# Graph attention and a mixture of experts on one core: the second block of maxima behind the group's first score tile

## What was changed

Of the blocks that belong to a group, only the first is issued ahead of the score tiles; the second, where there is one, is issued behind the first score tile. Groups with g = 1, 2, 3, 4, 7 and 8 have two blocks; g = 5 and g = 6 have one, and their order stays. Where no score tiles follow, in the last step, the second block is issued at once. The order of blocks among themselves and every wait stay as they are, and VectorE's, ScalarE's and GpSimd's programs too.

```diff
-                        def max_blocks():
-                            for b in blocks if other else ():
+                        def max_blocks(some):
+                            for b in some if other else ():
                                 if b == 0 and ahead + u == 2:
                                     beyond = nxt != parity
                                     pe.wait_ge(q_in, 32 * (PAIRS * (c + 1) + 1) if beyond else 32 * (PAIRS * c + pair + 2))
                                 max_block(other[0], other[2], other[3], b)
 
-                        if g != 6:
-                            max_blocks()
+                        at_once = blocks[:0] if g == 6 else blocks[:1]
+                        max_blocks(at_once)
                         scored = the_step(u + (g + 1) // NG)
                         for i in range(GROUPS[(g + 1) % NG]) if scored else ():
                             score(scored[0], scored[1], scored[2], scored[3], (g + 1) % NG, i)
-                            if g == 6 and i == 1:
-                                max_blocks()
+                            if i == (1 if g == 6 else 0):
+                                max_blocks(blocks[len(at_once):])
+                        if not scored:
+                            max_blocks(blocks[len(at_once):])
                         for i in range(GROUPS[g - 1]):
                             weigh(s, u, h, g - 1, i)
```

## The computation

```python
x = x + gnn(layernorm(x), adj, Wks, Wqs, Wvs, Wo)
x = x + ffn(layernorm(x)[None], gw1, gb1, gw2, gb2, we1, be1, we2, be2)[0]

def gnn(nodes, adj, Wks, Wqs, Wvs, Wo):
    keys, queries, values = (einsum('nj,hjk->hnk', nodes, W) for W in (Wks, Wqs, Wvs))
    atts = einsum('hqk,hmk->hqm', queries, keys) / 64 ** 0.5
    atts = atts - 1e16 * (1.0 - maximum(adj, eye))[None]
    return einsum('hqm,hmk,hko->qo', softmax(atts), values, Wo)
```

## The kernel as it stood

| | |
|---|---|
| median of 3 runs | 2328.52 us (2327.7 to 2329.0) |
| profiled execution, own time | 2328.55 us |
| profiled execution, span | 2326.2 us |
| granted TensorE clock, mean | 0.953 |

### Profiler output for the unedited kernel

One profiled execution on the slowest core, in us unless ns is written; L12 is line 12 of the kernel. 1 busy time (PEld: TensorE's weight loads), 2 busy tenths in 40 slices (PEclk: granted clock), 3 DMA queues, 4 the chain that ended last, 5 costly groups with the idle time before them and its releaser, 6 DMA issues. The chain is left out here.

```text
span 2326.2 us, 60003 instructions
## 1 busy us (share of the span) xinstructions
PE 2089.8 (90%) x23629; PEld 1712.3 (74%) x23630; DVE 1898.4 (82%) x4418; ACT 1738.0 (75%) x2519; POOL 866.8 (37%) x981
## 2 busy tenths in 40 slices
PE   3959999999999999999999999999999996417993
PEld 2636888888888888888788888888888875316882
DVE  4638999999999999999999999999999973573444
ACT  3447989889898989898898989989898880403551
POOL 3002343434343434344443434443434340006771
PEclk9978999999999999999999999999999997558997
DMA  5772333333333333434343333333333219625666
GB/s 147 181 212 69 98 98 98 95 102 99 97 94 103 91 105 90 108 86 110 86 112 85 106 91 108 88 102 95 103 94 86 47 33 215 166 96 124 150 149 214
DMA packets 269121, 257.90 MB, mean 111 GB/s; under 512 B 162625, under 2 KB 229953, under 8 KB 268097
## 3 DMA queue, kind: packets, MB, share of 16 engines
q1 hardware_dynamic: 253552, 219.35, 36.5%
q0 software_dynamic: 6528, 17.83, 2.6%
q10 hardware_dynamic: 8784, 17.17, 2.0%
HBM read 142.71 MB, written 37.90 MB: 78 GB/s over the span
## 5 line engine op out<-in xcount | busy, mean ns | idle before, releaser
L675 ACT ACTIVATE prob<-scores 128x768 f32<-128x768 f32 (+1 forms) x832 | 727.0, 874 | 39.6 <-PE scores L748 23.9
L746 PE MATMUL scores<-Q,K 128*128 128x256 f16 x2704 | 737.6, 273 | 0.2 <-ACT prob_hl L677 0.2
L747 PE MATMUL scores<-Q,K 128*128 128x256 f16 x2704 | 737.6, 273 | 0.0
L677 ACT ACTIVATE prob_hl<-scores 128x768 f16<-128x768 f32 (+1 forms) x832 | 730.6, 878 | 0.0
L527 POOL TENSOR_TENSOR prob_hl<-prob,prob_hl 128x768 f16<-128x768 f32 x208 | 344.1, 1654 | 1031.9 <-ACT prob_hl L677 1031.9
L589 DVE TENSOR_TENSOR prob_hl<-prob,prob_hl 128x768 f16<-128x768 f32 (+1 forms) x624 | 673.3, 1079 | 58.3 <-ACT prob_hl L677 56.6
L762 PE MATMUL outp<-V,prob_hl 128*128 128x129 f16 x5408 | 585.4, 221 | 2.9 <-DVE prob_hl L589 2.1
L764 PE MATMUL outp<-V,prob_hl 128*128 128x65 f16 x5408 | 563.7, 193 | 0.0
L576 DVE CUSTOM_DVE_ANT_0 ring<-ring,mask 128x512 f32<-128x512 f32 (+1 forms) x784 | 497.9, 670 | 51.7 <-PE ring L725 42.6
L725 PE MATMUL ring<-K,Q 128*128 128x512 f16 (+1 forms) x1456 | 482.7, 370 | 37.8 <-ACTq L692 24.4
L762 PEld LDWEIGHTS outp<-V,prob_hl 128*128 128x128 f16 x5408 | 490.2, 97 | 25.9 <-DVE prob_hl L589 3.4
(11 more groups left out here) (170 smaller groups left out, 2031.2 us busy)
## 6 DMA issues: line engine op xcount, KB each, us to landing
K<-K SPq DMA_DIRECT2D x104, 416.0 KB, 4.0
stage<-in_adj SPq DMA_DIRECT2D x97, 416.0 KB, 3.2
stage<-in_adj_t SPq DMA_DIRECT2D x97, 416.0 KB, 4.2
w<-in_w_all SPq DMA_DIRECT2D x105, 79.0 KB, 2.8
w_dram<-w SPq DMA_DIRECT2D x104, 79.0 KB, 2.5
w<-w_dram ACTq DMA_DIRECT2D x4, 2048.0 KB, 14.0
q_dram<-qk SPq DMA_DIRECT2D x52, 128.0 KB, 2.5
K<-qk SPq DMA_DIRECT2D x52, 128.0 KB, 2.5
```

The costliest lines, as they stand in the source:

```text
L675: a.activation(prob[:, g % 2, 0:cols], scores[:, g % 2, 0:cols], ACT.Exp)
L677: a.activation(prob_hl[:, g % 2, HI, 0:cols], scores[:, g % 2, 0:cols], ACT.Exp).then_inc(probs_done, 1)
L746: pe.matmul(o, K[:, h, t * P:(t + 1) * P], Q[:, parity, h, :], start=True, stop=False)
L747: pe.matmul(o, K2[:, u, t * P:(t + 1) * P], Q2[:, u, :], start=False, stop=False)
```

## On the chip

The kernel needs nearly the same time, 0.15% less.

The changed kernel took 2325.33 us (median; 2321.96 to 2327.64), the kernel before 2328.74 us in the same comparison. The ratio is 0.9985, with a 95% interval of 0.9978 to 0.9991: 3.4 us less, where 32 us were forecast, and outside the range given.

The account below looks back on a forecast made before the run. The prediction took TensorE's pace to bound the kernel in attention. From 2328.5 us it took off 50 us for hidden ring waits and added 18 us for VectorE's lag, giving 2296 us, range 2274 to 2322.

Parts of the forecast that it names:

- TensorE sets the pace, being busy 396.89 of 400 us: In attention the kernel goes at TensorE's pace: 198 matmuls a step, 24.0 steps of 16.7 us in 400 us.
- The stalls at the ring hold TensorE up by about 0.6 us a step, 65 us in all: Second blocks wait for VectorE at the ring 324 times, 100.8 us; some 0.2 us each counted as real, 65 us.
- A score tile of 0.33 us ahead of the second block hides the wait: Three matmuls of 0.11 us put before the second block fill a wait up to 0.33 us with work due anyway.
- VectorE doesn't see the second block late: At the ring, VectorE needs about 0.67 us for the first block; the second now comes about 0.54 us behind it.
- 50 us are won and 18 us are given back by VectorE's lag: Covering most of 65 us wins 50; steps 0.5 us shorter bring VectorE near 96%, its growing lag taking 18 back.
- The other side: the second block stands behind the score tile's wait for ScalarE: If ScalarE is late, VectorE starves: 0.1 us in each of 104 steps, 2339 us; slower by over 0.2%: chance 0.08.

## Looking back

### Why the prediction was wrong

**The main cause.** The change takes TensorE's stall at the ring away (from 100.8 to 8.8 us), but the step's length is set, 0.07 us below the old one, by a loop over three engines that passes the stall by. All times here are counted from the row turn, the place, once in each step, where TensorE brings the negated maxima of the next step into `ring` (L733). From there TensorE works without a wait up to its products with the values of group 7. Behind them ScalarE copies the sums, 6.76 us from the turn, and then works without a break, over the exponents of groups 1 to 4 and two mask pieces, for 7.7 us. Behind the exponents of group 4 come VectorE's subtraction for the low half of that group, the last block of maxima, the row maximum and the negated maximum (16.24 us), and only then the next row turn. In the kernel before, the negated maximum started at 16.22 us, and TensorE, late by its stalls, turned at 16.54 us. In the changed kernel it starts at 16.24 us, and the turn comes at 16.47 us. The products of group 4 do start 0.14 us sooner (15.86 instead of 16.00 us), but half of it goes into waiting for the maximum.

There is a second cause, in the last chunk of queries. ScalarE has no mask pieces to make there, and the loop is looser. In six of the changed kernel's last seven steps the negated maximum starts 0.02 us behind a subtraction of GpSimd (L551, 0.48 us) and takes 0.49 us instead of 0.17; TensorE waits for it, and the seven steps take 16.79 us on average, where the kernel before took 16.41. That gives back 2.7 us of some 6 that the change had won in the other chunks. It is read from the traces; no kernel was run that takes the collision alone away.

The loop is shown by cuts. VectorE's maxima shorter by 32 of 512 columns, 0.4 us of its work in a step, won 2.5 us in the changed kernel, and the negated maximum stayed within 0.02 us of its place. One tile of three taken from the exponents of group 1, inside ScalarE's run, won 29 us (4 of them in the last chunk, where the collision was gone); the same cut in group 6, outside it, won 1.4 us. With shorter maxima and shorter exponents of group 1 together, the changed kernel took 2283.35 us and the kernel before with the same cuts 2297.81 us: with the loop shorter, the same change is worth 14.5 us instead of 3.4 us.

Point by point:

- *TensorE sets the pace, being busy 396.89 of 400 us.* This is the step that failed. It was read from a busy share and not from a chain: a stall of TensorE behind ScalarE's copy is not on the loop that closes last. When 18 of 52 low-half products of a step were left out of the changed kernel, it took 2311.91 us, 13 us less, where TensorE's pace would have given some 60 (an estimate from 0.033 us for each product). Those behind ScalarE's copy brought nothing: the products of group 4 came 0.28 us sooner, and the row turn then waited 0.29 us for the maximum. Only those ahead of the copy came through, 0.09 us a step, some 9 us; the other 4 us are the last chunk's, where the collision was gone. The Trainium skill, in Perfetto Trace Analysis, section Identifying the Most-Contended Engine, says that the matmul busy share is no good measure of how close a kernel is to roofline. This case agrees: in the 16.54 us of a step that looks 99% busy TensorE is stalled for some 0.5 us.
- *The stalls at the ring hold TensorE up by about 0.6 us a step, 65 us in all.* Right in size, as a delay of its matmuls, and wrong as a price in time. The intervals between the products of neighbouring groups, against the same intervals in kernels that don't stall there, give 0.22 us (group 0), 0.18 us (group 1) and 0.12 us (group 3): 0.52 us a step, 54 us in all.
- *A score tile of 0.33 us ahead of the second block hides the wait.* Right: the idle time of weight loads there fell from 100.8 to 8.8 us.
- *VectorE doesn't see the second block late.* Right: its waits for a block went down, from 133 places to 104 (38.8 to 30.2 us).
- *50 us are won and 18 us are given back by VectorE's lag.* The give-back is the term that was mis-sized: nearly everything was given back, as 3.4 us were measured. TensorE arrives sooner and waits for low halves instead, 33.3 us for VectorE's of group 0 and 21.5 us for GpSimd's of group 1, and at the turn for the maximum. VectorE's load was not the reason: with 0.4 us a step less of it the changed kernel took 2322.88 us, 2.5 us less and no more.
- *The other side: the second block stands behind the score tile's wait for ScalarE.* It did not come about: from 200 to 1900 us TensorE's score tiles waited for ScalarE once, 0.2 us, in the changed kernel.

What stays open: that the copy's place ahead of the exponents of group 1 makes the run start so late (ScalarE is idle for 0.70 us before it, in both kernels) is read from the traces; a kernel with the copy moved was not tried. Why the change moves GpSimd's subtraction and the negated maximum onto each other in the last chunk was not followed up either.

### What to carry to other kernels

A wait of the busiest engine is worth its length only if that engine's lateness reaches the place where the loop closes. Choose one event that comes once in each step, here the row turn, and count from it when the things it needs are ready. If the change doesn't bring the last of the others sooner, the gap between that one and the event is the most that it can win. In the kernel before, the negated maximum ended at 16.39 us and the turn came at 16.54 us: 0.15 us at most, of which 0.07 us were won, against 0.5 us of stalls. That could have been read before the change was made. Where several chains end within some 0.1 us of each other, a cut in one of them shows little until the other is cut too: shorter maxima won 2 us, shorter exponents of group 1 29 us, and both together 42 us. So a change that looks worthless may pay later.

And look at all steps, not at one: the median step was 0.05 us shorter, and seven steps at the end took back about half of it.

### What the runs showed that was not expected

Idle time just ahead of an instruction doesn't mark the chain. VectorE's waits of about 0.3 us for the first block behind the row turn and 0.32 us at the low half of group 6 pointed at the row turn as a costly detour. With ScalarE's exponents of group 6 shortened by a third, VectorE waited longer for group 2 instead (0.45 us, where it had been 0.21), and the kernel took 2323.89 us, 1.4 us less. ScalarE held TensorE and VectorE both, although with a busy share of 90% in attention (359 of 400 us) it is less loaded than either. Its slack lies in front of its copy of the sums (0.70 us) and of its copy of the turned row (0.83 us), and none of it in the 7.7 us behind the first.

One VectorE instruction on two columns (the negated maximum) took 0.17 us in 916 places and 0.48 to 0.50 us in the 20 where it started some 0.02 us behind the same GpSimd subtraction (0.48 us). It ended each time 0.03 us behind GpSimd's, as if it had waited for it. A change that touches neither engine's program can still bring two such instructions together.
